# Row maxima staged through a DRAM buffer, turned at key tile 38 and issued ahead of the key and query rows

**Trace summary.** How to read it: one execution, slowest core, us unless ns; L and a number is a source line. 1 busy time by engine, 2 the same in 40 slices (tenths; PEclk the granted TensorE clock), 3 DMA queues, 4 the chain that set the end, 5 groups by cost and what they waited for, 6 DMA issues and landing times. The chain is left out here.

```text
span 4009.7 us, 79058 instructions
## 1 busy us (share of the span) xinstructions
PE 3552.4 (89%) x30112; PEld 1427.1 (36%) x30112; DVE 2370.6 (59%) x4263; ACT 2280.9 (57%) x4426; POOL 752.7 (19%) x675
## 2 busy tenths in 40 slices
PE   1699999988999997825999999999999999997999
PEld 0133333333333332501333333333333333334665
DVE  2577676776667773624565656555666656614555
ACT  0177676776677777601665656566666656672222
POOL 2112122111112110222222212212222222000000
PEclk7599798998889988955998989899999989998999
DMA  4432322333343320045143334333243433101000
GB/s 87 67 56 61 57 58 57 77 66 68 59 68 63 58 43 7 1 78 85 30 69 63 67 51 67 69 53 64 56 67 66 69 62 67 25 2 35 5 5 9
DMA packets 114443, 211.91 MB, mean 53 GB/s; under 512 B 18377, under 2 KB 64889, under 8 KB 114074
## 3 DMA queue, kind: packets, MB, share of 16 engines
q1 hardware_dynamic: 114074, 206.79, 28.8%
HBM read 157.78 MB, written 47.84 MB: 51 GB/s over the span
## 5 line engine op out<-in xcount | busy, mean ns | idle before, releaser
L493 ACT ACTIVATE probs<-a_scores 128x512 f32<-128x512 f32 (+1 forms) x3328 | 1810.2, 596 | 768.5 <-PE a_scores L329 729.7
L594 DVE CUSTOM_DVE_ANT_1 a_masked<-a_rowmax,a_mbias 128x802 bf16<-128x802 f32 x1024 | 1000.1, 993 | 757.1 <-PE a_rowmax L360 746.9
L589 DVE TENSOR_REDUCE a_mx<-a_rowmax 128x1 f32<-128x802 f32 x1024 | 980.9, 989 | 479.3 <-PE a_rowmax L360 472.3
L329 PE MATMUL a_scores<-qx,kx 52*128 52x256 bf16 (+1 forms) x6656 | 1060.4, 285 | 124.8 <-PEq L371 122.0
L360 PE MATMUL a_rowmax<-kx,qx 49*128 49x401 bf16 x4096 | 1035.6, 362 | 123.3 <-PEq L353 95.9
L341 PE MATMUL a_pv<-probs,vx 128*9 128x256 f32 (+1 forms) x13344 | 1093.3, 400 | 8.3 <-issue 7.6
L329 PEld LDWEIGHTS a_scores<-qx,kx 52*128 52x128 bf16 (+1 forms) x6656 | 398.5, 98 | 952.9 <-issue 554.7
L320 PE MATMUL a_scores<-a_mbiasT,ident_bf 128*128 128x512 bf16 (+1 forms) x1664 | 524.6, 394 | 62.3 <-PEq L371 49.4
L360 PEld LDWEIGHTS a_rowmax<-kx,qx 49*128 49x128 bf16 x4096 | 297.7, 98 | 236.1 <-issue 102.8
L341 PEld LDWEIGHTS a_pv<-probs,vx 128*9 128x9 f32 (+1 forms) x13344 | 200.1, 89 | 475.6 <-issue 353.3
L644 POOL TENSOR_SCALAR a_mbias<-a_mask_in 128x1601 bf16<-128x1601 int32 x32 | 180.2, 5631 | 506.1 <-POOLq L642 505.1
(11 more groups left out here) (133 smaller groups left out, 2117.0 us busy)
## 6 DMA issues: line engine op xcount, KB each, us to landing
kx<-key_parts SPq DMA_DIRECT2D x768, 100.1 KB
key_parts<-a_kparts SPq DMA_DIRECT2D x32, 1200.8 KB, 4.6
a_ctxT<-in_ctxT SPq DMA_DIRECT2D x32, 800.5 KB, 18.4
a_mask_in<-in_mask SPq DMA_DIRECT2D x16, 1601.0 KB, 22.3
qx<-query_parts SPq DMA_DIRECT2D x768, 16.0 KB
qx<-a_mrow SPq DMA_DIRECT2D x512, 1.5 KB
a_keep<-key_mask SPq DMA_DIRECT2D x16, 400.2 KB, 16.7
query_parts<-a_qparts SPq DMA_DIRECT2D x32, 192.0 KB, 2.1
```

Source lines behind the costliest of these rows:

```text
L329: mm = nc.tensor.matmul(scores[bank][0:w, pp * S:(pp + 1) * S], kx[at:at + ROWS, par, p, t * P:t * P + w], qx[at:at + ROWS, par, p, :], st ...
L493: nc.scalar.activation(probs[0:w, u % NPB, :], scores[bank][0:w, :], ACT.Exp, scale=SCALE)\
L589: nc.vector.tensor_reduce(mx[:, qt, j, p, half:half + 1], src, AX.XY, ALU.max)\
L594: nc.vector.tensor_tensor_reduce(masked[:, k % 2], src, over, 1.0, LOWEST, ALU.add, ALU.max, mx[:, qt, j, p, half:half + 1]).then_inc(rm_f ...
```

**Starting point.**

| what | value |
|---|---|
| time, median of 3 runs | 4015.37 us (3980.45 to 4030.85) |
| the profiled execution: time; span | 4011.54 us; 4009.7 us |
| TensorE matmul busy (PE) | 3552.4 us, 89% |
| VectorE (DVE); ScalarE (ACT); GpSimd (POOL) | 59%; 57%; 19% |
| waits of TensorE at L371, whole span | 122.0 us in 15 (layer 0), 49.4 us in 7 (layer 1) |
| the same in 300 to 1500 us (layer 0) | 81.7 us in 13, longest 9.7; granted clock 0.89 |
| the same in 2000 to 3500 us (layer 1) | 15.3 us in 6, longest 2.9; granted clock 0.96 |
| layer 1, L371 at tile 0 to L371 at tile 26 | 2113.2 to 2177.0 us behind a wait of 2.6 us; 2229.3 to 2280.3 us behind none |
| layer 1, TensorE's mask transposes of tile 38; end of that step (L371) | 2874.52 us; 2897.7 us |
| GpSimd's last operation of the first half's maxima | 701.99 us (layer 0), 2857.43 us (layer 1) |
| `query_parts` (192 KB) written to DRAM | 2.1 us from issue to landing |

**Task.**

```python
# x: (16, 256, 128), ctx: (16, 1601, 128), 16 heads of 8
q, k, v = heads(layernorm(x) @ Wq.T + bq), heads(ctx @ Wk.T + bk), heads(ctx @ Wv.T + bv)
scores = einsum('bnlh,bnph->bnlp', q, k) / sqrt(8)
attn = softmax(where(mask, scores, -1e8), axis=-1)      # needs each row's maximum
x = x + tanh(gate) * (merge(einsum('bnlp,bnph->bnlh', attn, v)) @ Wo.T + bo)
```

**Patch.** The parts lie in `nparts` and `mrow` in another order, so that one part of four head pairs is contiguous. SyncE writes `mrow` with one transfer to a DRAM buffer (`max_parts`), waits for it, and reads it back with two transfers to `qx`, where eight transfers from `mrow` did it. The turning moves from tile 42 to 38 (the mask's transposes of 38 to 40 move to 39 to 41). In the loop's steps SyncE takes the first half's maxima between the writes of query and key parts and `load_parts(0)`, where it took them behind `load_parts(0)`.

```diff
-AT_T = (35, 36, 37, 38, 39, 40)
-AT_MAX_A = 42
+AT_T = (35, 36, 37, 39, 40, 41)
+AT_MAX_A = 38
...
-        nparts = sb("nparts", [P, QT, 2, HP // 2, 3], BF16)
+        nparts = sb("nparts", [P, QT, 2, 3, HP // 2], BF16)
...
-        MAX_IN = 16 * HP
+        MAX_IN = 16 * 2
...
-            def put_maxima(of, half):
+            def stage_maxima(half):
                 sp.wait_ge(mrow_ready, 1)
                 sp.sem_inc(mrow_ready, -1)
+                sp.dma_start(mscr[half], mrow[:, :]).then_inc(max_staged, 16)
+
+            def place_maxima(of, half):
+                sp.wait_ge(max_staged, 16)
+                sp.sem_inc(max_staged, -16)
                 for j in range(2):
-                    for p in range(HP // 2):
-                        r = 3 * (j * (HP // 2) + p)
-                        sp.dma_start(qx[64 * j + MAX_ROW:64 * j + ROWS, of, 4 * half + p, :], mrow[r:r + 3, :])\
-                            .then_inc(max_in, 16)
+                    sp.dma_start(qx[64 * j + MAX_ROW:64 * j + ROWS, of, 4 * half:4 * half + 4, :],
+                                 mscr[half, 3 * j * (HP // 2):3 * (j + 1) * (HP // 2)]
+                                 .rearrange("(s p) q -> s p q", s=3)).then_inc(max_in, 16)
...
             if exp:
-                put_maxima(par, 1)
+                stage_maxima(1)
+                place_maxima(par, 1)
...
                 sp.dma_start(kscr[par].rearrange("s p c k -> (p c) s k"), kparts[:, :, :]).then_inc(staged, 16)
+            if exp and mx_on:
+                stage_maxima(0)
+                place_maxima(nxt, 0)
+            if prep:
                 sp.wait_ge(staged, 32)
                 sp.sem_inc(staged, -32)
                 sp.sem_inc(parts_free, 1)
...
                 load_parts(0)
                 if not exp:
                     load_parts(1)
-            if mx_on:
-                put_maxima(nxt, 0)
+            if mx_on and not exp:
+                stage_maxima(0)
+                place_maxima(nxt, 0)
```

More of the change, by code:

```diff
@@ L194, in attention @@
         parts_in = [[sem(f"parts_in{par}{half}") for half in range(2)] for par in range(2)]
+        max_staged = sem("max_staged")
         max_in = sem("max_in")
@@ L214, in attention @@
         mrow_ready = sem("mrow_ready")
-        kscr, qscr, bscr, keepscr = scratch
+        kscr, qscr, bscr, keepscr, mscr = scratch
         PARTS_IN = 16 * (4 * NPROD + (2 if first else 0))
-        MAX_IN = 16 * HP
+        MAX_IN = 16 * 2
         with nc.Block() as block:
@@ L409, in pe_body @@
                         mm = nc.tensor.transpose(scores_bf[bank][0:6 * HP // 2, qt * P:(qt + 1) * P],
-                                                 nparts[:, qt].rearrange("q j p s -> q (j p s)"), ident_bf[:, :])
+                                                 nparts[:, qt].rearrange("q j s p -> q (j s p)"), ident_bf[:, :])
                     mm.then_inc(filled, 1)
@@ L624, in split_maxima @@
                 rest = nm[:, half]
-                nc.gpsimd.tensor_copy(nparts[:, :, :, :, 0], rest)
+                nc.gpsimd.tensor_copy(nparts[:, :, :, 0, :], rest)
                 pool.drain()
-                nc.gpsimd.tensor_tensor(rest, rest, nparts[:, :, :, :, 0], ALU.subtract)
+                nc.gpsimd.tensor_tensor(rest, rest, nparts[:, :, :, 0, :], ALU.subtract)
                 pool.drain()
-                nc.gpsimd.tensor_copy(nparts[:, :, :, :, 1], rest)
+                nc.gpsimd.tensor_copy(nparts[:, :, :, 1, :], rest)
                 pool.drain()
-                nc.gpsimd.tensor_tensor(nparts[:, :, :, :, 2], rest, nparts[:, :, :, :, 1], ALU.subtract)\
+                nc.gpsimd.tensor_tensor(nparts[:, :, :, 2, :], rest, nparts[:, :, :, 1, :], ALU.subtract)\
                     .then_inc(nparts_ready, 1)
@@ L1338, in _ @@
                 nc.vector.tensor_copy(ident_bf[:, :], ident[:, :])
-        scratch = (kscr, qscr, bscr, keepscr)
+        mscr = nc.dram_tensor("max_parts", [2, 3 * HP, S], BF16, kind="Internal").ap()
+        scratch = (kscr, qscr, bscr, keepscr, mscr)
         with ExitStack() as both:
```

**Forecast.** The prediction took TensorE, busy 89% of the span, to bound the steps. It summed 4015 + 35 (layer 0) + 50 (layer 1) = 4100 us, with a range from 4020 to 4165.

**After the run.** Run time went up by 3.1%.

The changed kernel takes 4132.2 us (median of 4 runs, 4130.21 to 4143.53), the kernel before, run beside it, 4016.91 us: a ratio of 1.0307 with a 95% interval of 1.0237 to 1.0378. It is slower by 115 us. The profiled executions took 4143.53 and 4011.54 us, with spans of 4141.7 and 4009.7 us.

A forecast was written before the change was run, and what follows sets the result against it.

The forecast's parts named there:

- The direction and the way: Step boundaries: TensorE's wait moves from the maxima to the loaded rows and grows; 0.55 for slower by over 2%.
- The term of layer 0: Layer 0 boundaries: TensorE waits about 9 us instead of 5.2, some 3 us more in 13 steps, +35 us.
- Its reading of the old wait: Layer 0: TensorE stopped near 724.7 us and went on at 729.9, having waited for maxima issued behind the row loads.
- The term of layer 1: Layer 1, 7 steps off the back edge: about 2 us wait, 9 us lost clock each; +65, discounted to +50.
- its price of the clock: Layer 1: halved clock after a wait, 63.8 us for half a step against 51.0, some 9 us more each.
- The waits at the back edge: Layer 1, every second step: waits of 2.4 to 2.9 us at the loop's back edge, which the change leaves.
- The way to a faster kernel: Layer 0: loads land in 12 us, 80 us of waits and clock losses vanish, near 3910 us; chance 0.08.

**Why the prediction was right, and which of its terms was too small.**

The change made the kernel slower by 3.1% (4132.2 against 4016.91 us) because SyncE now waits for the row maxima, turned at key tile 38, before it issues the loads of the next batch row's keys and queries, and TensorE needs those at tile 0 of the next step. The loads begin 9.9 us after the key write in layer 0 and 20.8 us in layer 1, where it was 4.7 us in both. Three runs show it. The kernel before, turned at tile 38, with SyncE only waiting for the copied maxima ahead of those loads and every transfer as it was, took 4114.62 us (ratio 1.0305). The change with its DRAM buffer and its turn at 38, but with the maxima behind the loads again, took 4008.65 us (ratio 0.9986). The whole change turned at tile 35, so that the loads begin after 6.2 and 14.6 us, took 4023.08 us (ratio 1.0061).

By layers, the wait alone brought 67.4 of the 73.1 us that the change lost in layer 0, but only 20 of the 57.4 us of layer 1, for there the lower clock of the whole change did not come with it. That the hold is behind layer 1's loss too is shown by the turn at 35: with it the same stretch of layer 1 took 1575.7 us, against 1642.2 with the turn at 38 and 1584.8 before.

- **The direction and the way were right.** The prediction said that the wait would move from the maxima to the loaded rows and grow. The waits for rows went from 95.9 us in 2 to 224.1 us in 22, those of layer 0 that the profile puts down to the maxima from 122.0 us in 15 to 69.4 in 7. It gave 4100 us in a range of 4020 to 4165.
- **The term of layer 0 was too small: +35 us predicted, +73.1 us measured.** The prediction let the loads begin 6.7 us later and land 21 us after their first issue, so that one boundary's wait grew from 5.2 to 9 us. It then counted some 3 us, not the 3.8 of its own figures (13 x 3.8 = 49), left out the boundary that lay ahead of its window, and put the other losses of the layer at nothing. Its reading of the old wait held: by the semaphores' updates in the trace, the loads landed 19.3 to 25.9 us after their first issue, and the wait ended 1.8 to 3.3 us behind that, with the maxima. The size that it had wrong is the landing, 21 us where the loads took 24.6 on average after the change (22.7 before; 21.4 at the boundary that it read). Over the 14 boundaries the loads begin 5.1 us later and take 1.9 us longer to land, and the 2.5 us by which the maxima came in behind them are saved: the waits grow from 6.5 to 10.7 us each, from 91.0 to 150.2 us in all, which is 59.2 of the 73.1 us. Of the rest 7.5 us are longer busy time of TensorE and 6.4 us other idle time. Why the loads took longer is open.
- **The term of layer 1 came out near, +50 us predicted and +57.4 us measured, in part by luck.** There the loads had landed some 14 us before the step's end, and the hold, 16 us longer, used that slack up. Eight new waits for rows of 0.75 to 3.5 us sum to 16.2 us, and the waits at the loop's back edge, where one pass ends and the next begins, rose from 15.3 to 16.6 us. The rest is nearly all longer busy time: 39.1 us, of which 26.7 lie in the eight half steps (26 key tiles each) that begin at boundaries off the back edge, 3.3 us each. The prediction had counted 9 us of lost clock and 2 us of waiting in each of 7 steps (7 x 11 = 77, written as 65 and cut to 50), so its price of the clock was too high. The other 12.5 us lie in the six half steps behind the back edge. Those were busy 52.4 to 63.4 us in the kernel before and 52.6 to 63.5 us after, so that these 12.5 us cannot be put down to the change.
- **The waits at the back edge stayed, as predicted.** Six waits of 2.4 to 2.9 us at every second step of layer 1, taken for the loop's back edge, were there when the maxima were issued behind the loads through DRAM (15.5 us in 6) and when they were turned at tile 35 ahead of them (15.1 us in 6). That it is the back edge fits their place in the loop; no run took it away.
- **The way to a faster kernel did not come.** It needed the loads to land in 12 us once the eight small transfers were gone. They landed after 21 us or more. Even with the turn at 35, which puts the maxima in place early and holds the loads only 6.2 us, the boundaries of layer 0 waited 6.4 us each (90.3 us in 14) against 6.5 before: the loads began 1.4 us later and took 1.2 us longer to land, which used up the 2.4 us saved at the maxima.

Why the loads are slow can be seen in part: the DMA share stays at 0.52 to 0.57 while the rows are loaded (1018 to 1042 us after the change, in stretches of 3 us). The Trainium skill, "DMA: Bandwidth & Descriptors", section "Rules for kernel authors", says that a transfer whose outermost dimension has fewer than 16 entries runs on at most that many of the 16 engines; these loads have 8 rows outermost, and the trace agrees nearly, with a share a little over half. No run here changed that shape, so what it costs is not shown.

**What to carry to other kernels.**

A transfer moved ahead of others in an in-order issue queue brings with it every wait in front of it, and holds all that stands behind. Before moving it, take from the trace when each transfer behind it is needed, and when it lands: here the loads had no slack in layer 0, and a start 5.1 us later made the waits 4.2 us longer, while layer 1 could give some 10 us for nothing (with the turn at 35). When two things land close together at the end of a wait, the one that the wait names need not be the one that sets most of it: before, layer 0's waits of 6.5 us were put down to the maxima, which came in only 2.7 us behind the rows.

**What the runs showed that had not been expected.**

- The way through DRAM is cheap where the queue is free: from the issue of the write to that of the reads 1.4 us, and 0.9 us of issuing (0.31 + 0.56) in place of the 5.5 us of eight direct transfers. Put behind the loads, the same write held SyncE for 14 us at one boundary (1012.30 to 1026.33).
- What a short wait costs, and that the cost is not fixed: at one boundary of layer 1 after the change, TensorE stood for 3.46 us, and the granted clock was at 0.50, half of full speed, in the two stretches of 4 us that followed, with 22 and 25 matmuls in place of 38. The half step with that wait in it took 59.9 us (2982.5 to 3042.4), where one without took 51.0. But with SyncE's wait put in alone, a wait of 5.1 us at another boundary of layer 1 was followed by a half step of 51.4 us (2972.1 to 3023.5). No run shows what decides between the two.
- How near the edge the order stands: three key tiles in the turn separate almost no loss (ratio 1.0061 with the turn at 35) from the whole loss (1.0307 at 38).
